# Causal scores as 32-row matmuls for two graphs at a time, without block-diagonal keys, and new step orders for every body

### What is the reference?

```python
x = x + gnn(layernorm(x), adj)                      # stage G: masked graph attention
h = rmsnorm(layernorm(x), ln1_w)                    # stage A begins
q = (h @ wq.T).reshape(B, T, 4, 32).transpose(0, 2, 1, 3)
k = (h @ wk.T).reshape(B, T, 2, 32).transpose(0, 2, 1, 3)
v = (h @ wv.T).reshape(B, T, 2, 32).transpose(0, 2, 1, 3)
q, k = rope(q), rope(k)
k, v = repeat(k, 2), repeat(v, 2)                   # each key head serves two query heads
scores = einsum('bhtd,bhsd->bhts', q, k) / sqrt(32)
att = softmax(where(causal, scores, -1e30))
x1 = layernorm(x) + einsum('bhts,bhsd->bhtd', att, v).reshape(B, T, C) @ wo.T   # stage T begins
weights = top2(softmax(rmsnorm(x1, ln2_w) @ router_w.T))
out = sum_e weights[:, e] * ((silu(f @ w1[e].T) * (f @ w3[e].T)) @ w2[e].T)     # stages E, F
return x + x1 + out
```

### What was edited?

Narrow scores, two PSUM banks, orders of their own.

The rotary result is written head by head with the four graphs side by side, so that a transposition of one head gives 128 rows of 4 graphs x 32 channels. `qT` then holds per head the four graphs' queries on four strips of 32 rows, and `kT` the two key heads in the same way; `kbd`, its clearing and its four block copies are gone, and one VectorE copy of 128 x 256 takes their place. Four transpositions of keys to 64 rows become two to 128 rows. A scores step makes two graphs: two mask matmuls, into `a0` and `t2`, and then for each head a matmul of 32 rows for the one graph and one for the other. There are two such steps in a body in place of four. `t2` is also stage T's bank, so the first step waits until routing has read it. The second step waits for the exponentials of the first two graphs. FILLING and DRAINING become lists with an order for each body, and ORDER is laid out anew.

```diff
-FILLING = { "pe": ..., "act": ..., "dve": ..., "pool": ..., "sp": ... }
+FILLING = [ ...six such tables, one a body... ]
 ORDER = {
     "pe": """
-        T.yT F.x.7 G.h T.wo F.u.7 F.t.6 G.st T.f G.p1.0 F.d.6 E.x.0 A.hN T.lg T.lt E.u.0 G.p1.1 G.o1.0 F.t.7 T.rank A.q F.d.7 E.x.1 E.u.1
-        E.t.0 E.x.2 G.v1.0 G.p1.2 E.u.2 E.d.0 G.o1.1 A.k E.t.1 G.v1.1 E.x.3 G.p1.3 E.u.3 E.d.1 G.o1.2 A.s2.0 E.x.4 E.t.2 G.v1.2 E.u.4 E.d.2
-        A.s2.1 E.t.3 E.x.5 A.o2.0 G.o1.3 E.u.5 A.s2.2 G.v1.3 A.v2.0 E.x.6 E.d.3 A.o2.1 G.ot E.t.4 A.s2.3 A.v2.1 E.u.6 A.o2.2 E.d.4 A.v2.2
-        E.t.5 A.o2.3 E.d.5 A.v2.3""".split(),
+        T.yT G.h F.x.7 T.wo F.u.7 F.t.6 G.st T.f G.p1.0 F.d.6 A.hN E.x.0 T.lg G.p1.1 T.lt E.u.0 A.q E.x.1 F.t.7 T.rank G.o1.0 E.u.1 F.d.7 G.v1.0
+        E.t.0 E.x.2 G.p1.2 G.o1.1 E.d.0 E.u.2 G.v1.1 E.t.1 A.k E.x.3 E.d.1 G.p1.3 E.u.3 E.t.2 G.o1.2 A.s2.0 E.x.4 E.d.2 G.v1.2 E.u.4 E.t.3 A.o2.0
+        E.x.5 G.o1.3 A.v2.0 E.u.5 A.s2.1 G.v1.3 E.d.3 A.o2.1 E.t.4 E.x.6 G.ot A.v2.1 E.d.4 A.o2.2 E.u.6 A.v2.2 E.t.5 A.o2.3 E.d.5 A.v2.3""".split(),
...
-DRAINING = {
-    "sp": """
-        F.l.7 E.l.0 E.l.1 E.l.5 E.l.4 E.l.3 N.nx E.l.2 E.l.6 T.fx T.f""".split(),
...
+DRAINING = [
...
+        "pe": """
+            F.x.7 F.u.7 F.t.6 E.x.0 E.u.0 F.d.6 E.x.1 F.t.7 E.u.1 F.d.7 E.t.0 E.x.2 E.u.2 E.d.0 E.x.3 E.t.1 E.u.3 E.d.1 E.x.4 E.u.4 E.t.2 E.x.5
+            E.d.2 E.t.3 E.d.3 E.u.5 E.t.4 E.x.6 E.d.4 E.u.6 E.t.5 E.d.5""".split(),
...
+        "sp": """
+            E.l.0 F.l.7 E.l.1 E.l.2 E.l.3 E.l.5 E.l.6 E.l.4""".split(),
...
-        qc, qs, qk = sb("qc", [L, GB, QK]), sb("qs", [L, GB, QK]), sb("qk", [L, GB, QK])
-        qT = sb("qT", [C, GB, L])
-        kbd = sb("kbd", [C, GB, NH, L])
+        qc, qs, qk = sb("qc", [L, GB, QK]), sb("qs", [L, GB, QK]), sb("qk", [L, NH + NKV, GB * HD])
+        qT, kT = sb("qT", [GB * HD, NH, L]), sb("kT", [GB * HD, NKV, L])
...
+        score_p = [a0, t2]
...
-                table = FILLING if g < 6 else DRAINING if g >= NG - 1 else ORDER
+                table = FILLING[g] if g < 6 else DRAINING[g - NG + 1] if g >= NG - 1 else ORDER
...
-            pool.memset(kbd[:], 0.0).then_inc(S["ready"], 1)
...
-                    act.activation(qT[:].rearrange("c b l -> c (b l)"), a0[:], ACT.Copy).then_inc(S["qT"], 1)
-                    act.wait_ge(S["kT_ps"], a + 1)
-                    act.activation(kbd[3 * HD:C, :, 3, :], a1[HD:2 * HD, :].rearrange("c (b l) -> c b l", b=GB), ACT.Copy).then_inc(S["kp"], 1)
-
-                def kh_():
-                    act.wait_ge(S["kd"], 2 * a + 1)
-                    act.activation(kbd[2 * HD:3 * HD, :, 2, :], a1[0:HD, :].rearrange("c (b l) -> c b l", b=GB), ACT.Copy).then_inc(S["kp"], 1)
+                    act.activation(qT[:].rearrange("c h l -> c (h l)"), a0[:], ACT.Copy).then_inc(S["qT"], 1)
...
-                        last = act.activation(p2[j % 2][:, h, :], a0[:, h * L:(h + 1) * L], ACT.Exp, bias=nm2[:, j, h:h + 1],
+                        last = act.activation(p2[j % 2][:, h, :], score_p[j % 2][:, h * L:(h + 1) * L], ACT.Exp, bias=nm2[:, j, h:h + 1],
...
-                    dve.tensor_tensor(qk[:], qc[:], qs[:], ALU.add).then_inc(S["qk"], 1)
+                    dve.tensor_tensor(qk[:].rearrange("p h (b d) -> p b h d", b=GB), qc[:].rearrange("p b (h d) -> p b h d", d=HD),
+                                      qs[:].rearrange("p b (h d) -> p b h d", d=HD), ALU.add).then_inc(S["qk"], 1)
...
-                    dve.tensor_copy(kbd[0:HD, :, 0, :], a1[0:HD, :].rearrange("c (b l) -> c b l", b=GB)).then_inc(S["kd"], 1)
-
-                def kh_():
-                    dve.wait_ge(S["kp"], 2 * a + 1)
-                    dve.tensor_copy(kbd[HD:2 * HD, :, 1, :], a1[HD:2 * HD, :].rearrange("c (b l) -> c b l", b=GB)).then_inc(S["kd"], 1)
+                    dve.tensor_copy(kT[:].rearrange("c h l -> c (h l)"), a1[:, 0:NKV * L]).then_inc(S["kT"], 1)
...
-                    for j in range(GB):
-                        last = pe.transpose(a1[0:NKV * HD, j * L:(j + 1) * L], qk[:, j, NH * HD:QK], ident[:])
+                    for i in range(NKV):
+                        last = pe.transpose(a1[:, i * L:(i + 1) * L], qk[:, NH + i, :], ident[:])
                     last.then_inc(S["kT_ps"], 1)
...
-                def score2(j):
-                    if j == 0:
+                def score2(i):
+
+                    if i == 0:
+                        pe.wait_ge(S["kT"], a + 1)
                         pe.wait_ge(S["qT"], a + 1)
-                        pe.wait_ge(S["kd"], 2 * a + 2)
-                        pe.wait_ge(S["kp"], 2 * a + 2)
+                        if late(a, 1):
+                            pe.wait_ge(S["slots"], RANK * (a - 1) + BANK_AT)
                     else:
-                        pe.wait_ge(S["e2"], 4 * a + j)
-                    pe.matmul(a0[:].rearrange("p (h l) -> p h l", h=NH), identb[:],
-                              causal[:].unsqueeze(1).broadcast_to([L, NH, L]), start=True, stop=False)
-                    pe.matmul(a0[:], qT[:, j, :], kbd[:, j].rearrange("c h l -> c (h l)"), start=False, stop=True).then_inc(S["s_ps"], 1)
+                        pe.wait_ge(S["e2"], 4 * a + 2)
+                    for ps in score_p:
+                        pe.matmul(ps[:].rearrange("p (h l) -> p h l", h=NH), identb[:],
+                                  causal[:].unsqueeze(1).broadcast_to([L, NH, L]), start=True, stop=False)
+                    for h in range(NH):
+                        for q, ps in enumerate(score_p):
+                            of_graph = slice((2 * i + q) * HD, (2 * i + q + 1) * HD)
+                            last = pe.matmul(ps[:, h * L:(h + 1) * L], qT[of_graph, h, :], kT[of_graph, h % NKV, :],
+                                             start=False, stop=h == NH - 1)
+                            if h == NH - 1:
+                                last.then_inc(S["s_ps"], 1)
```

More of the change, by code:

```diff
@@ new lines @@
+FILLING = [
+    {
+        "pe": """
+            G.h G.st G.p1.0 G.p1.1 G.p1.2 G.o1.0 G.v1.0 G.p1.3 G.o1.1 G.v1.1 G.o1.2 G.v1.2 G.o1.3 G.v1.3 G.ot""".split(),
+        "act": """
+            G.h G.st G.p1.0 G.o1.0 G.p1.1 G.v1.0 G.p1.2 G.o1.1 G.v1.1 G.p1.3 G.o1.2 G.v1.2 G.o1.3 G.v1.3""".split(),
+        "dve": """
+            G.sp G.c.0 G.p1.0 G.c.1 G.p1.1 G.c.2 G.p1.2 G.c.3 G.p1.3 N.nx G.ot M.na""".split(),
+        "pool": """
+            N.nx G.ot M.na""".split(),
+        "sp": """
+            N.nx""".split(),
+    },
+    {
+        "pe": """
+            G.h A.hN G.st A.q A.k G.p1.0 A.s2.0 G.p1.1 A.o2.0 A.s2.1 A.v2.0 G.o1.0 G.p1.2 G.v1.0 G.p1.3 A.o2.1 G.o1.1 G.v1.1 G.o1.2 A.v2.1 A.o2.2
+            G.v1.2 G.o1.3 A.v2.2 G.v1.3 A.o2.3 G.ot A.v2.3""".split(),
+        "act": """
+            G.h A.hN A.v G.st A.kk A.s2.0 A.s2.1 A.o2.0 G.p1.0 G.o1.0 A.v2.0 G.p1.1 G.v1.0 A.s2.2 G.o1.1 G.p1.2 G.v1.1 A.o2.1 G.o1.2 A.v2.1 G.p1.3
+            G.v1.2 A.o2.2 A.s2.3 G.o1.3 A.v2.2 G.v1.3 A.o2.3 A.v2.3""".split(),
+        "dve": """
+            G.sp A.q A.kk A.s2.0 A.s2.1 G.c.0 G.p1.0 G.c.1 G.p1.1 N.nx A.s2.2 G.c.2 A.z G.c.3 G.p1.2 G.p1.3 A.s2.3 A.rb G.ot M.na""".split(),
+        "pool": """
+            N.nx G.ot M.na""".split(),
+        "sp": """
+            N.nx""".split(),
+    },
+    {
+        "pe": """
+            T.yT A.hN G.h T.wo A.q T.f G.st T.lg G.p1.0 T.lt G.p1.1 A.k T.rank A.s2.0 G.o1.0 G.p1.2 G.v1.0 A.o2.0 A.s2.1 G.o1.1 A.v2.0 G.p1.3 A.o2.1
+            G.v1.1 G.o1.2 A.v2.1 G.v1.2 A.o2.2 A.v2.2 G.o1.3 G.v1.3 A.o2.3 G.ot A.v2.3""".split(),
+        "act": """
+            A.hN G.h A.v T.f G.st T.lt A.kk G.p1.0 T.wo G.o1.0 A.s2.0 A.s2.1 G.p1.1 G.v1.0 A.o2.0 T.lg G.o1.1 A.v2.0 G.p1.2 G.v1.1 A.o2.1 A.s2.2
+            A.v2.1 G.o1.2 G.p1.3 G.v1.2 A.o2.2 A.s2.3 G.o1.3 A.v2.2 G.v1.3 A.o2.3 T.rank A.v2.3""".split(),
+        "dve": """
+            T.yT G.sp T.wo A.q G.c.0 T.lg G.p1.0 A.kk T.rank T.id G.c.1 A.s2.0 A.s2.1 T.le G.p1.1 G.c.2 G.p1.2 A.s2.2 A.s2.3 T.lw N.nx G.c.3 G.p1.3
+            G.ot A.z A.rb M.na""".split(),
+        "pool": """
+            T.ms T.bs T.sc.0 T.sc.1 T.sc.2 N.nx T.sc.3 T.sc.4 T.sc.5 G.ot T.sc.6 T.sc.7 M.na""".split(),
+        "sp": """
+            T.fx N.nx T.f""".split(),
+    },
+    {
+        "pe": """
+            G.h T.yT A.hN T.wo G.st G.p1.0 G.p1.1 T.f A.q G.p1.2 T.lg G.o1.0 A.k T.lt G.v1.0 G.p1.3 T.rank G.o1.1 A.s2.0 G.v1.1 A.o2.0 G.o1.2 A.v2.0
+            G.v1.2 A.s2.1 G.o1.3 A.o2.1 G.v1.3 A.v2.1 G.ot A.o2.2 A.v2.2 A.o2.3 A.v2.3""".split(),
+        "act": """
+            G.h G.st A.hN T.wo A.v T.f G.p1.0 G.p1.1 T.lt A.kk G.o1.0 G.v1.0 T.lg G.o1.1 G.p1.2 A.s2.0 G.v1.1 A.s2.1 G.o1.2 A.o2.0 G.p1.3 G.v1.2
+            A.v2.0 G.o1.3 A.o2.1 G.v1.3 A.s2.2 A.v2.1 A.s2.3 A.o2.2 A.v2.2 A.o2.3 A.v2.3""".split(),
+        "dve": """
+            T.yT G.sp N.nx T.wo G.c.0 G.p1.0 G.c.1 T.id G.p1.1 A.q G.c.2 G.p1.2 T.lg T.le A.kk T.rank T.lw A.s2.0 A.s2.1 G.c.3 A.z G.p1.3 T.tab
+            A.s2.2 A.s2.3 G.ot M.na A.rb""".split(),
+        "pool": """
```

(50 more changed lines are left out.)

101 lines of the change are left out of this document (69 added, 32 removed).

### Where does the old version spend its time?

The page is one execution under the profiler, slowest core; times in us unless marked ns, Lnnn a source line. Parts: engine busy times, 40 slices in busy tenths (PEclk is TensorE's granted clock), DMA queues, the critical chain, the costliest instruction groups (busy, mean ns, idle before and its releaser), DMA issues. The chain is left out here.

```text
span 1636.2 us, 37637 instructions
## 1 busy us (share of the span) xinstructions
PE 1430.2 (87%) x9942; PEld 988.1 (60%) x9942; DVE 1224.5 (75%) x3984; ACT 1136.4 (69%) x4390; POOL 939.9 (57%) x849
## 2 busy tenths in 40 slices
...
DMA packets 175630, 95.91 MB, mean 59 GB/s; under 512 B 33173, under 2 KB 171069, under 8 KB 175165
## 3 DMA queue, kind: packets, MB, share of 16 engines
...
## 5 line engine op out<-in xcount | busy, mean ns | idle before, releaser
L485 POOL DMA_INDIRECT out<-ys,xt x264 | 420.6, 1593 | 393.4 <-DMA out<-ys,xt 183.5
L469 POOL DMA_INDIRECT routed<-fx,slot x256 | 265.0, 1035 | 152.0 <-DVE slot L912 78.3
L1193 PE MATMUL bank<-w_s,xT 128*128 x528 | 220.9, 501 | 41.9 <-ACT xT L644 25.8
L1212 PEld LDWEIGHTS bank<-w_s,hsT 128*128 128x128 f32 (+1 forms) x1584 | 216.0, 197 | 53.4 <-ACT hsT L651 27.3
L1212 PE MATMUL bank<-w_s,hsT 128*128 (+1 forms) x1584 | 233.0, 284 | 15.7 <-ACT hsT L651 12.6
L975 DVE SCALAR_TENSOR_TENSOR hg<-sg,bank 128x341 f32<-128x341 f32 x264 | 133.8, 507 | 112.9 <-ACT sg L638 112.2
L587 ACT ACTIVATE p<-ub,nm 128x128 f32<-128x128 f32 x512 | 198.8, 398 | 14.1 <-DVE nm L797 13.9
L1196 PE MATMUL bank<-w_s,xT 128*128 x528 | 201.7, 465 | 0.9 <-DVE hu L983 0.8
L638 ACT ACTIVATE sg<-bank,xt 128x341 f32<-128x341 f32 x264 | 144.1, 546 | 73.9 <-PE bank L1193 73.0
L598 ACT ACTIVATE p<-bank,nm 128x128 f32<-128x128 f32 x512 | 180.5, 367 | 13.4 <-DVE nm L803 11.0
L1018 PE MATMUL bank<-ident,p 128*128 128x128 f32 x1024 | 157.3, 279 | 14.2 <-ACT ogT L618 7.2
(11 more groups left out here) (178 smaller groups left out, 3097.0 us busy)
## 6 DMA issues: line engine op xcount, KB each, us to landing
xt<-routed SPq DMA_DIRECT2D x264, 65.5 KB, 1.8
...
out<-ys,xt POOLq DMA_INDIRECT x264
routed<-fx,slot POOLq DMA_INDIRECT x256, 2.4
...
```

What stands on the lines that cost most here:

```text
L469: pool.indirect_dma_start(routed, bass.IndirectOffsetOnAxis(slot[p][:, i:i + 1], 0), fx[p][:, i // GB, i % GB, :], None).then_inc(S[f"sc{p ...
L485: pool.indirect_dma_start(out_rows, bass.IndirectOffsetOnAxis(xt[r][:, C:C + 1].bitcast(I32), 0), ys[r][:], None, compute_op=ALU.add, **bo ...
L1193: pe.matmul(h1_p[:, 0:HID], xT[q][:], w1_e, start=True, stop=True).then_inc(S["h1"], 1)
L1212: last = pe.matmul(y_p[:, 0:C], hsT[r % 2][0:n, c, :], w2_e[c], start=c == 0, stop=c == 2)
```

### How fast was the old version?

| | |
|---|---|
| three runs | 1636.31, 1641.29, 1643.22 us, median 1641.29 |
| profiled execution | 1638.01 us, span 1636.2 us |
| granted TensorE clock, mean | 0.968 of full speed |
| busy: PE, PEld, DVE, ACT, POOL | 1430.2, 988.1, 1224.5, 1136.4, 939.9 us |
| DMA | 95.91 MB, mean 59 GB/s |

### What did the forecast say?

The prediction took TensorE to bound the steady run and chains to bound fill and drain: 1641 us less 38 us over 25 steady bodies and 22 us at both ends gives 1581 us, range 1535 to 1625.

### What happened to the run time?

New time over old: 0.9556, so faster.

The kernel with the change takes 1570.38 us (median of four runs, 1565.57 to 1573.17) against 1642.26 us before (four runs): ratio 0.9556, 95% interval 0.9507 to 0.9605, so 4.4% faster. The profiled execution has a span of 1567.2 us (before 1636.2) at a mean granted clock of 0.957.

A forecast was written before the change was run, and what follows sets the result against it.

The forecast's parts named there:

- TensorE is the limit of the steady run: Steady run: TensorE was taken as the limit, busy 95.61 of 100 us, VectorE 84.85 and ScalarE 80.38.
- strips of 32 rows of two graphs run side by side: Scores matmuls: two graphs take 1.06 us if their 32-row strips overlap, 2.13 us one by one; 1.3 us taken.
- The steady sum: Steady body: 1.5 us less from scores, 0.3 us from transpositions, 0.3 us allowed for waiting; 1.5 us in all.
- The scores term: Scores matmuls in a steady body: two graphs from 2.04 us to 1.3 us, so 1.5 us less over two steps.
- The two transpositions fewer: Steady body: two transpositions dropped at 0.15 us each, giving 0.3 us.
- a longer wait ahead of the second scores step: Steady body: 0.3 us allowed as a loss before the second scores step.
- What comes off TensorE there comes off the time: Steady run: TensorE work saved shortens the time; key copies leaving VectorE and ScalarE are slack; 38 us over 25 bodies.
- The way in which the prediction saw the kernel end slower: Strips don't overlap, switches empty the array, exponentials stall TensorE 1 us a body, nothing won at ends: about 1665 us; slower 0.06.
- The ends: Fill and drain, bound by chains: orders for each body close part of some 30% idle time; 22 us for both.
- The scatters, which stay in series, cap it: Fill and drain: GpSimd's scatters, waiting 59.8 us for the scatter before, limit how much idle time new orders close.
- The fill: First bodies, said to be bound by chains; its gain was included in the 22 us for both ends.

### Why was the prediction right, and which of its terms were not?

The change made the kernel 4.4% faster, 1570.4 us against the predicted 1581 us. The main cause is not one part of it: 36 of the 69 us between the profiled executions were gained in the three last bodies that still have routing, where with the old order of steps back nothing of it was left; 28 us in the 25 steady bodies, by scores matmuls of two graphs that overlap on TensorE, under an order that was laid out for them; 5 us in the first six bodies. The predicted split was 38 us in the steady run and 22 us at both ends, so the sum came this close partly by luck: 10 us too much in the one term, 19 us too little in the other.

To see the steady body term by term, the records of TensorE in the 25 steady bodies are added up from the start of each to the start of the next, in us a body (idle time apart). The two columns on the right are kernels made to separate the causes: the kernel after with the matmuls of the two strips issued one strip after the other, and the kernel after with the old steady order.

| TensorE, us a steady body | before | after | strips in turn | old steady order |
|---|---|---|---|---|
| scores matmuls | 3.66 | 2.18 | 3.28 | 2.18 |
| mask matmuls | 0.89 | 1.05 | 1.05 | 1.06 |
| transpositions of queries and keys | 0.93 | 0.66 | 0.66 | 0.71 |
| all others, the same instructions in each kernel | 36.44 | 37.05 | 37.04 | 37.44 |
| idle | 2.23 | 2.09 | 2.12 | 3.32 |
| body | 44.14 | 43.03 | 44.14 | 44.71 |

*TensorE is the limit of the steady run, and strips of 32 rows of two graphs run side by side: right.* With the same matmuls issued strip by strip, so that neighbours lay on different strips only where the one gave way to the other, a scores step took 1.64 us instead of 1.09 us, a steady body 44.14 instead of 43.03 us, and the kernel 1604.0 instead of 1570.4 us. 44.14 us is also what a steady body took before the change: without the overlap nothing of the steady gain is left. The Trainium skill, "TensorEngine Tiling (Array Packing)", section "Tiling Modes", says that tiles load weights and multiply in parallel and that a change of tiling mode drains the engine. The trace agrees with the first: the matmuls of a pair start 0.01 us apart. With the second goes that the two mask matmuls ahead of a step take 0.53 us from the first to the strips' first, where a mask took 0.22 us before its key matmul in the kernel before, so about 0.1 us more at the switch; no run shows what the array does in it.

*The steady sum: 1.5 us of a body predicted, 1.11 us measured.* The scores term itself came out as predicted, 1.48 us a body, but both of its prices were too high. The prediction took 2.04 us for two graphs before, from busy time, and 1.3 us after. Busy time holds the tail of a matmul that the next instruction overlaps, so for a group as short as this it is more than the step from one to the next; the prediction, and the text on the profile before, took the two for the same. From start to start, the four graphs of a body of the kernel before took 0.90, 0.86, 0.95 and 0.95 us:

```profile
725.25 1.02 PE L1109 MATMUL bank<-kbd,qT 128*128 128x512 f32 x2
726.15 0.30 PE L1180 MATMUL bank<-ident,xt 128*128 128x128 f32 x1
...
729.23 1.02 PE L1109 MATMUL bank<-kbd,qT 128*128 128x512 f32 x2
730.09 0.49 PE L1205 MATMUL bank<-ident,hu 128*128 128x128 f32 x3
...
733.01 1.02 PE L1109 MATMUL bank<-kbd,qT 128*128 128x512 f32 x2
733.96 0.43 PE L1128 MATMUL bank<-pT,hE 128*32 128x128 f32 x8
...
737.03 1.02 PE L1109 MATMUL bank<-kbd,qT 128*128 128x512 f32 x2
737.98 0.43 PE L1134 MATMUL bank<-pT,qkv 128*32 128x128 f32 x8
```

and the two steps of a body of the kernel after 1.09 us each:

```profile
709.12 1.16 PE L1255 MATMUL bank<-kT,qT 32*128 32x128 f32 x16
710.21 0.33 PE L1329 MATMUL bank<-ident,xt 128*128 128x128 f32 x1
...
716.49 1.16 PE L1255 MATMUL bank<-kT,qT 32*128 32x128 f32 x16
717.58 0.43 PE L1277 MATMUL bank<-pT,hE 128*32 128x128 f32 x8
```

So two graphs took 1.83 us and then 1.09 us. Each price was about 0.2 us too high, and in the difference the errors cancelled, which is luck. The two transpositions fewer gave 0.27 us, against 0.3 us predicted. What the sum had wrong is what it took off. It allowed 0.3 us for a longer wait ahead of the second scores step; among TensorE's waits from 400 to 1200 us none stands at the scores. Instead the masks cost 0.16 us more, and the matmuls that the change did not touch 0.61 us more, which the sum did not have; idle time fell by 0.14 us. What lengthened the untouched matmuls, by a tenth of a microsecond here and there, was not sought out.

*"What comes off TensorE there comes off the time": wrong as it stood.* It held only together with the new order. The same scores under the old steady order took 44.7 us a body, more than before the change, and 1608.8 us in all with the new orders kept at both ends. With the old orders everywhere the new scores made the kernel slower than before, 1674.0 us, ratio 1.0172 (1.0132 to 1.0213); about half of that loss lies in the first six bodies, at a lower granted clock, and its cause there is open. Under the old steady order the waits that the trace lists for TensorE rose from 1.9 to 3.1 us a body, most of the rise on results of ScalarE and VectorE that now came too late (`pT`, `ys`); under the new order they are 1.6 us. The matmuls that the change did not touch took 1.0 us a body more than before. So TensorE, though 94 of 100 us busy, did not hand on what it saved until the lists of all engines were laid out anew; which engine's list it was that counted was not tried. The way in which the prediction saw the kernel end slower named the wait for two graphs' exponentials; the waits that did it under the old orders were others.

*The ends: 22 us predicted, 41 us measured.* The prediction saw idle chains there but not which. In the three bodies 31 to 33 the old lists had TensorE's next expert tile behind the chain from the attention's output to the ranks of the tokens. Body 32 of the kernel before, timeline of TensorE (what ended an idle stretch stands in brackets):

```profile
1416.66 0.66 PE L1018 MATMUL bank<-ident,riE 128*128 128x128 f32 x4
1418.10 1.16 PE L1050 MATMUL bank<-wo_s,yT 128*128 128x128 f32 x8 [0.78 <-DVE yT L835]
...
1426.30 0.19 PE L1154 MATMUL bank<-ohb,before 128*128 128x40 bf16 x1 [2.39 <-DVE ohb L857]
...
1426.83 1.40 PE L1193 MATMUL bank<-w_s,xT 128*128 x2 [0.25 <-ACT xT L644]
```

From the first transposition of the chain (1416.66) to the first expert matmul (1426.83) it is 10.2 us, and the tile and all tiles behind it wait for that, though some other work is done meanwhile. In the kernel after the tile's matmuls stand inside the chain:

```profile
1377.29 0.60 PE L1158 MATMUL bank<-ident,riE 128*128 128x128 f32 x4
1377.73 0.74 PE L1342 MATMUL bank<-w_s,xT 128*128 x2
...
1384.22 0.43 PE L1293 MATMUL bank<-fT,rout 128*32 128x128 f32 x8 [0.36 <-ACT fT L709]
```

The last tile of a body is worked off in the next body. From the first matmul of one body's last tile to that of the next one's, in the stretches that end in bodies 31 to 34, it was 51.8, 56.4, 49.6 and 40.2 us before and 42.9, 47.8, 40.0 and 30.9 us after, so 8.9, 8.6, 9.6 and 9.2 us less: these four stretches are the 36 us. Moving only that chain back to the front of the lists in the three bodies cost 8.7, 7.8 and 8.7 us in the first three stretches and nothing in the fourth (29.8 us), 20 us in all. So the chain is nearly all of the first three. Putting back the whole old lists of these bodies cost 39 us, and the fourth stretch then took 40.0 us again.

In that fourth stretch the trace shows another step in the way. In the old list of VectorE the table of the last tiles (`cnti` to `fresh`) stands ahead of copies of expert outputs (`ys`) that TensorE needs; in body 33 of the kernel before it takes 7.7 us:

```profile
1502.40 0.16 DVE L924 TENSOR_SCALAR cnti<-runc 128x8 int32<-128x8 f32 x1
...
1509.86 0.23 DVE L966 TENSOR_SCALAR fresh<-trl,small 128x16 f32<-128x16 f32 x1
...
1510.73 0.34 DVE L993 TENSOR_SCALAR ys<-bank,xt 128x128 f32<-128x128 f32 x1
```

and TensorE stands idle for 5.5 us:

```profile
1511.22 0.88 PE L1205 MATMUL bank<-ident,hu 128*128 128x128 f32 x3 [5.48 <-DVE ys L993]
```

In the new list of body 33 the table is VectorE's last step, and TensorE's longest wait in this stretch is 1.0 us. No run moved the table alone, so its share is read from the trace and not shown by a run; the granted clock of the stretch, 0.80 before and 0.93 after, has a share too.

*"The scatters, which stay in series, cap it": borne out for the last bodies, but not shown.* The stretch with experts alone took 120 us in the kernel before and 119 us after, although its lists were new. In it GpSimd waited 44.4 us for the preceding scatter in the kernel before and 42.9 us after, 19 times each. No run made the scatters shorter.

*The fill: little gained.* It took 257.2 us before and 252.3 us after. Its share of the 22 us was not stated, and no run here was made for it. Another kernel with the same first bodies as the kernel after reached body 6 at 244.2 us, at a higher granted clock, so the 5 us can't be put down to the lists.
